# Routed experts: the down weights are loaded from ScalarE's queue instead of SyncE's

## The chip, the cores and the metric

One core of a Trainium2 chip runs the whole program; the metric is the device time of one execution in microseconds (us), here the median of three. One further execution was recorded by the hardware profiler, and all rows below come from it. Engines are called as in the profile: PE is TensorE (PEld its weight loads), DVE VectorE, ACT ScalarE, POOL GpSimd, SP SyncE. A letter q behind a name (SPq, ACTq) means the engine's instruction sequencer: the part that runs register arithmetic, waits for semaphores and issues DMAs.

## The reference

A transformer layer on 2 x 1024 tokens of width 512: pre-norm causal attention, then a pre-norm mixture of experts. The change touches only the routed experts: of 64 experts, each token's four best are run and mixed.

```python
logits = flat @ router_w
_, topk_idx = jax.lax.top_k(logits + router_bias, K)          # K = 4
...
g = jax.nn.silu(jnp.einsum('nd,edf->nef', flat, wg))          # d = 512, f = 128
u = jnp.einsum('nd,edf->nef', flat, wu)
routed = jnp.einsum('ne,nef,efd->nd', comb, g * u, wd)
```

Each expert has two weights that go up (`wg`, `wu`, 256 KB each) and one that comes down (`wd`, 256 KB).

## The kernel before

The 8192 (token, expert) pairs are sorted by expert into tiles of 64 slots, and 192 such tiles are dealt out to eight lanes of 24 tiles each. A lane walks through its 24 tiles in order, so it needs new weights only where the expert changes between two of its tiles. Two lanes make a pair (128 slots, the full partition height), and four pairs, numbered j = 0 to 3, make one round i. There are 24 rounds, so 96 pairs, called pair n with n = 4i + j. Each lane has one buffer for its weights, `lane_w[n]`, with `wg`, `wu` and `wd` side by side: lanes 0 to 3 lie in the tile named `ring`, lanes 4 to 7 in the one named `XT`, and rows of the profile name them so.

The engines work on the pairs like this:

- POOL (`gather_tokens`) gathers the pair's 128 token rows by an indirect DMA.
- PE does, for pair n: `turn_slots(n+1)` (four transposes, L1099), `expert_up(n)` (16 matmuls, L1112), `turn_hidden(n-1)` (one transpose, L1120), `expert_down(n-2)` (four matmuls, L1128).
- ACT does, for pair n: `turned_tokens(n+1)` (copies the turned tokens out of PSUM, L796; `expert_up(n+1)` needs it), `silu(n)` (L801; needs `expert_up(n)`), `store_y(n-3)` (issues two DMAs that write the result rows to memory, L807).
- DVE does `expert_hidden` (L1442), `hidden_turned` (L1448) and `expert_y` (copies a finished pair's result to `yb`, L1454).
- SP loads weights, in the order of its program. For each lane it reads the tile's code with `value_load` (L512), a read of `row_e` in on-chip memory; from it come the expert e and a flag `new`. The DMAs are issued with `cond=new`: without a new expert the issue still takes place and counts on its semaphore, but moves nothing. `load_up` waits until the up matmuls of the lane's previous tile are done (`e_up`), and issues two DMAs (L518); `load_down` waits for the down matmuls of its previous tile (`e_down`) and issues one (L526).

SP's order in a round is: up 0, up 1, down 0, up 2, down 1, up 3, down 2, down 3, and then the next round. Before the loop, SP waits after pair 1 for the last down matmuls of the shared experts (`down_done`, since lanes 4 to 7 reuse their buffer).

Waits are made by a helper, `wait` (L144), which leaves out those against a constant of zero or less.

Of the kernel before, what the change touches and what calls it, by code (L numbers as in the profile page):

```python
# [21 lines left out]
E, F, TOPK = 64, 128, 4  # L22
# [7 lines left out]
LANES = 8  # L30
LANE_TILES = -(-((TOPK * NTOK - E) // SUB + E) // LANES)
SLOTS = LANES * LANE_TILES * SUB
JP = LANES // 2
# [3 lines left out]
EARLY = 2  # L37
# [103 lines left out]
def wait(eng, sem, value):  # L141

    if not (isinstance(value, int) and value <= 0):
        eng.wait_ge(sem, value)  # L144
# [8 lines left out]
def build_block(nc, x, wq, wk, wv, wo, router_w, router_bias, wg, wu, wd, swg, swu, swd, out):  # L153
    ctx = ExitStack()
    with ctx:
# [3 lines left out]
        def sem(name):  # L159
            return ctx.enter_context(nc.semaphore(name))  # L160

        def carve(arena, at, shape, dt=FP32):

            n = 1
            for d in shape[1:]:
                n *= d
            words = n * (2 if dt in (BF16, F16) else 4) // 4
            v = arena[0:shape[0], at:at + words]
            if dt != FP32:
                v = v.bitcast(dt)  # L170
            if len(shape) == 3:
                v = v.rearrange("p (a b) -> p a b", a=shape[1])
            if len(shape) == 4:
                v = v.rearrange("p (a b c) -> p a b c", a=shape[1], b=shape[2])
            return v, at + words
# [77 lines left out]
        row_e = carve(att, 13312, [1, LANES * LANE_TILES], U32)[0]  # L253
# [9 lines left out]
        lane_w = [carve(ring, n * 3 * C * F, [P, 3, C * F])[0] for n in range(4)]  # L263
# [8 lines left out]
        def bank(k, n=BANK):  # L272
            return PS[:, k * BANK:k * BANK + n]
# [76 lines left out]
        experts_in = sem("experts_in")  # L350
# [4 lines left out]
        down_done = sem("down_done")  # L355
# [3 lines left out]
        lane_down_in = [sem(f"lane_down_in{n}") for n in range(LANES)]  # L359
# [9 lines left out]
        e_down = sem("e_down")  # L369
# [24 lines left out]
        for j, (kind, a) in enumerate(jobs):  # L394
            if j >= MIX and kind != "T":
                inner.append([n for _, n in zip(range(INNER[mixed_jobs]), items)])
                mixed_jobs += 1
            else:
                inner.append([])
# [15 lines left out]
        def _(sp):  # L415
# [85 lines left out]
            for n in range(LANES):  # L501
                j, l = n // 2, n % 2
# [3 lines left out]

            def load_up(i, j):

                codes = []
                for n in (2 * j, 2 * j + 1):  # L510

                    code = sp.value_load(row_e[0:1, bass.ds(i * LANES + n, 1)], min_val=0, max_val=2 * E - 1)  # L512
                    e, new = sp.snap(code % E, min_val=0, max_val=E - 1), sp.snap(code // E, min_val=0, max_val=1)
                    codes.append((e, new))

                    wait(sp, e_up, JP * (i - 1) + j + 1)
                    for k, w in enumerate((wg, wu)):
                        sp.dma_start(lane_w[n][:, k, :],  # L518
                                     w[bass.ds(e, 1), :, :].rearrange("o (p c) f -> p (o c f)", c=C),
                                     cond=new).then_inc(lane_up_in[n], 16)  # L520
                return codes

            def load_down(i, j, codes):
                for n, (e, new) in zip((2 * j, 2 * j + 1), codes):
                    wait(sp, e_down, JP * (i - 1) + j + 1)
                    sp.dma_start(lane_w[n][:, 2, :], wd[bass.ds(e, 1), :, :].rearrange("o f d -> f (o d)"),  # L526
                                 cond=new).then_inc(lane_down_in[n], 16)

            def load_pairs(i, first):

                codes = []
                for j in range(JP):
                    if first and j == 2:

                        sp.wait_ge(down_done, 4 * EARLY)
                    codes.append(load_up(i, j))
                    if j:
                        load_down(i, j - 1, codes[j - 1])
                load_down(i, JP - 1, codes[JP - 1])

            sp.wait_ge(experts_in, 16)
            load_pairs(0, True)
            with sp.Fori(1, LANE_TILES) as i:
                load_pairs(i, False)
# [157 lines left out]
        def _(act):  # L702
# [89 lines left out]
            def turned_tokens(n, k):  # L792
                act.wait_ge(xg_turned, n + 1)

                wait(act, e_up, n - 1)
                act.activation(xgt[:, k % 2, :], bank(k % 2), ACT.Copy).then_inc(xgt_ready, 1)  # L796

            def silu(n, k):
                act.wait_ge(e_up, n + 1)
                wait(act, e_hidden, n - 1)  # L800
                act.activation(sg[:, k % 2, :], bank(2 + k % 2, F), ACT.Silu).then_inc(e_silu, 1)  # L801

            def store_y(i, j):
                act.wait_ge(yb_ready, JP * i + j + 1)
                rows = slot_y.rearrange("(j l i q) d -> j l i q d", l=2, i=LANE_TILES, q=SUB)
                for l in range(2):
                    act.dma_start(rows[j, l, bass.ds(i, 1), :, :].rearrange("o q d -> (o q) d"),  # L807
                                  yb[l * SUB:(l + 1) * SUB, j % 2, :]).then_inc(yb_stored[j % 2], 16)

            def expert_pairs(i, first, last):  # L810
                for j in range(JP):
                    n = JP * i + j
                    if not (last and j == JP - 1):
                        turned_tokens(n + 1, j + 1)
                    silu(n, j)
                    if not (first and j < 3):
                        store_y(i if j == 3 else i - 1, (j + 1) % JP if j < 3 else 0)

            turned_tokens(0, 0)
            expert_pairs(0, True, False)  # L820
            with act.Fori(1, LANE_TILES - 1) as i:
                expert_pairs(i, False, False)
            expert_pairs(LANE_TILES - 1, False, True)
            for j in range(1, JP):
                store_y(LANE_TILES - 1, j)
# [701 lines left out]
```

## Time and profile before

| | us |
|---|---|
| median of 3 runs (lowest, highest) | 1316.09 (1315.55, 1320.14) |
| the profiled execution, its own time | 1317.49 |
| span of the profiled execution, first to last instruction | 1315.7 |
| busy in that span: PE, DVE, ACT, POOL | 1191.4, 697.1, 468.1, 354.2 |

The stage of the routed experts begins with the first L1112 at 781.4 us of the span and ends at about 1170; ahead of it lie attention, the router and half of the shared experts, behind it the other half of the shared experts and the mixing of the results. A row of a timeline gives start, duration, engine, line, operation, the tiles written and read, and in brackets the idle time before it and what ended that. In rows of single lines, three durations stand as least, median and greatest, in ns.

### The profile page before, as it was taken

To read this page: it belongs to the slowest core of one execution; us is meant where nothing else is said; L and a number is where in the kernel's file an instruction comes from. 1 tells how busy PE (TensorE), PEld (TensorE's weight loads), DVE (VectorE), ACT (ScalarE), POOL (GpSimd) and SP (SyncE) were. 2 spreads that over 40 slices of the span, in tenths; PEclk is the share of its full clock that TensorE was granted. 3 is DMA by queue.
4 is the path that set the end of the run, shared out by engine and by line. 5 is a ranking of instruction groups with operands and counts; after the bars stand their busy time and mean duration, and the time that the engine had idled before them with its cause. 6 is when DMAs were issued, how large, how long until landed. Compare 5 with 4: busy or idle time off the path is not lost.

```text
span 1315.7 us, 27145 instructions
## 1 busy us (share of the span) xinstructions
PE 1191.4 (91%) x8599; PEld 544.7 (41%) x8599; DVE 697.1 (53%) x1180; ACT 468.1 (36%) x886; POOL 354.2 (27%) x504
## 2 busy tenths in 40 slices
PE   3989799899898998999999778999999998999999
PEld 2544233333333332355344334555444544544443
DVE  5335799989999895567851002332232222326272
ACT  1111388778788788334100001222222221211010
POOL 1000122222222222100247732223222322217460
PEclk9989799999999999999999989999999999999999
DMA  8233323123122120431000057877887698747460
GB/s 212 74 97 96 66 50 63 37 50 59 36 61 48 36 55 2 162 117 43 0 1 1 1 177 262 263 259 250 293 277 246 195 309 304 257 108 229 149 192 32
DMA packets 87891, 170.07 MB, mean 129 GB/s; under 512 B 17172, under 2 KB 19732, under 8 KB 87844
## 3 DMA queue, kind: packets, MB, share of 16 engines
q1 hardware_dynamic: 54708, 99.43, 25.4%
q0 software_dynamic: 14880, 42.04, 11.3%
q10 hardware_dynamic: 18256, 27.96, 6.4%
q8 instruction: 30, 0.49, 0.2%
q14 instruction: 17, 0.14, 0.0%
HBM read 225.13 MB, written 41.50 MB: 203 GB/s over the span
## 4 chain that ended last, share of the span: by engine, by line
PE 53%; DVE 17%; issue 10%; DMA 7%; POOL 6%; SPq 4%; ACT 2%; ACTq 1%; DVEq 0%; POOLq 0%
PE PS L1112 10%; DVE maxes L1183 6%; PE PS L905 6%; PE PS L1081 5%; PE PS L951 5%; PE PS L1128 5%; POOL slot_tokens L669 5%; DVE max_low L1185 4%; PE PS L1001 4%; PE PS L1064 4%; PE PS L844 4%; PE PS L1099 3%; DMA ring<-in_L_ffn_wu_dram 3%; PE PS L929 2%; SPq L518 2%
## 5 line engine op out<-in xcount | busy, mean ns | idle before, releaser
L749 ACT ACTIVATE att<-PS 128x512 f32<-128x512 f32 x576 | 312.5, 595 | 93.5 <-PE PS L929 87.7
L1183 DVE TENSOR_REDUCE maxes<-PS 128x2 f32<-128x128 f32 (+7 forms) x256 | 186.8, 749 | 32.2 <-PE PS L849 31.8
L951 PE MATMUL PS<-att,v_head 128*32 128x256 f32 (+1 forms) x2560 | 180.1, 372 | 0.9 <-POOL att L611 0.9
L844 PE MATMUL PS<-att 48*128 48x512 f16 (+7 forms) x768 | 128.3, 332 | 48.1 <-DVE max_low L1185 24.3
L1064 PE MATMUL PS<-XN,att 128*128 128x512 f16 x768 | 168.4, 381 | 3.5 <-DVE w_att L1454 2.2
L1185 DVE TENSOR_REDUCE max_low<-PS 128x2 f32<-128x1024 f32 x128 | 154.9, 1210 | 11.4 <-PE PS L844 11.0
L1442 DVE TENSOR_TENSOR w_att<-w_att,PS 128x128 f32<-128x128 f32 x96 | 27.6, 288 | 206.4 <-ACT w_att L801 206.4
L796 ACT ACTIVATE w_att<-PS 128x512 f32<-128x512 f32 x96 | 57.2, 597 | 198.5 <-PE PS L1099 198.5
L611 POOL TENSOR_SCALAR_AFFINE_SELECT att<-att 128x512 f32<-128x512 f32 (+1 forms) x96 | 74.9, 787 | 163.6 <-ACT att L749 162.4
L929 PE MATMUL PS<-att 50*128 50x512 f16 (+1 forms) x640 | 113.0, 365 | 4.8 <-ACT att L749 2.6
L844 PEld LDWEIGHTS PS<-att 48*128 48x128 f16 x768 | 37.2, 93 | 189.2 <-DVE maxes L1183 80.2
L1064 PEld LDWEIGHTS PS<-XN,att 128*128 128x128 f16 x768 | 75.1, 98 | 96.3 <-DVE w_att L1454 3.1
L679 POOL DMA_INDIRECT w_att<-xn_rows,idx x96 | 93.4, 972 | 77.2 <-POOL idx L677 74.1
L1081 PE MATMUL PS<-att,XT 128*128 128x512 f32 x256 | 113.5, 604 | 0.0
L1112 PE MATMUL PS<-ring,w_att 128*64 128x256 f32 x768 | 95.1, 390 | 11.2 <-DMA ring<-in_L_ffn_wu_dram 8.9
L1454 DVE COPY w_att<-PS 128x512 f32<-128x512 f32 x96 | 66.4, 692 | 72.1 <-DMA slot_y<-w_att 40.9
L1112 PE MATMUL PS<-XT,w_att 128*64 128x256 f32 x768 | 94.0, 387 | 7.8 <-issue 4.5
L782 ACT ACTIVATE w_att<-PS 128x512 f32<-128x512 f32 x32 | 19.1, 597 | 207.2 <-PE PS L1064 207.2
L951 PEld LDWEIGHTS PS<-att,v_head 128*32 128x32 f32 x2560 | 56.4, 109 | 72.2 <-issue 45.5
L1099 PEld LDWEIGHTS PS<-ident,w_att 128*128 128x128 f32 x384 | 53.6, 209 | 76.2 <-issue 76.2
L697 POOL DMA_INDIRECT ring<-slot_y,small x64 | 65.6, 1025 | 64.5 <-DMA slot_y<-w_att 27.5
L905 PE MATMUL PS<-XT,w_att 128*128 128x512 f32 x160 | 78.9, 635 | 2.8 <-issue 2.8
(145 smaller groups left out, 1221.7 us busy)
## 6 DMA issues: line engine op xcount, KB each, us to landing
ring<-in_L_ffn_wg_dram SPq DMA_DIRECT2D x96, 256.0 KB
ring<-in_L_ffn_wu_dram SPq DMA_DIRECT2D x96, 256.0 KB
ring<-in_L_ffn_wd_dram SPq DMA_DIRECT2D x96, 256.0 KB
XT<-in_L_ffn_wg_dram SPq DMA_DIRECT2D x96, 256.0 KB
XT<-in_L_ffn_wu_dram SPq DMA_DIRECT2D x96, 256.0 KB
XT<-in_L_ffn_wd_dram SPq DMA_DIRECT2D x96, 256.0 KB
slot_y<-w_att ACTq DMA_DIRECT2D x192, 128.0 KB
att<-q_stacks SPq DMA_DIRECT2D x64, 192.0 KB, 3.9
```

Source lines behind the costliest of these rows:

```text
L679: pool.indirect_dma_start(out=xg[:, j, :], out_offset=None, in_=xn2_rows[:, :], in_offset=bass.IndirectOffsetOnAxis(ap=idx[:, j:j + 1], ax ...
L749: act.activation(probs[:, n0 % RING, u * BANK:(u + 1) * BANK], bank((2 * n0 + u) % EXP_BANKS), ACT.Exp, scale=HD ** -0.5 / QK_SCALE ** 2). ...
L844: mm = pe.matmul(bank(at + u, n), q_max[b][rows, t * P:(t + 1) * P], k_max[b][rows, lo:lo + n], start=True, stop=not diagonal)
L905: mm = pe.matmul(bank(banks[j]), w, XT[:, c, g * BANK:(g + 1) * BANK], start=(c == 0), stop=(c == C - 1))
L929: mm = pe.matmul(PS[:, at:at + 2 * qn], k_exp[b][rows, kt * P:(kt + 1) * P], q_exp[b][rows, 2 * q0:2 * (q0 + qn)] .rearrange("p (t h q) -> ...
L951: mm = pe.matmul(PS[32 * r:32 * r + 32, at:at + qn], v_head[b][:, kt, :], probs[:, (NS * b + s) % RING, a:a + qn], start=s in (0, NS0), st ...
L1064: mm = pe.matmul(bank(2 * (n % 2) + k), shared_w[:, 2 * k + w, C * s + c, at:at + P], v[:, c, tokens], start=(c == 0 and w == 0 and v is x ...
L1081: mm = pe.matmul(bank(4 + t % 2), hidden[:, hc, (t % 4) * P:(t % 4 + 1) * P], swd_s[:, hc, :], start=(hc == 0), stop=(hc == HC - 1))
L1099: mm = pe.transpose(PS[:, (k % 2) * BANK + c * P:(k % 2) * BANK + (c + 1) * P], xg[:, j, c:D:C], ident[:, :])
L1112: mm = pe.matmul(PS[l * SUB:(l + 1) * SUB, at:at + 2 * F], xgt[:, j % 2, c * P + l * SUB:c * P + (l + 1) * SUB], lane_w[2 * j + l][:, 0:2, ...
L1183: dve.reduce_max(maxes[b][:, :, t], src, AXX).then_inc(side_read, 1)
L1185: dve.reduce_max(max_low[:, :, t - LOW_TILES], src, AXX).then_inc(side_read, 1)
```

## The change

SP keeps `load_up` alone. ACT gets a `load_down` of its own, with its own `value_load` and its own arithmetic for e and `new`. For pair n it stands after `store_y` and loads the down weights of pair n + 2, behind the same wait on `e_down`. The first two pairs' down weights are issued ahead of ACT's first `turned_tokens`, followed by a wait for `down_done`.

```diff
             def load_up(i, j):
 
-                codes = []
                 for n in (2 * j, 2 * j + 1):
...
-                    codes.append((e, new))
...
-            def load_down(i, j, codes):
-                for n, (e, new) in zip((2 * j, 2 * j + 1), codes):
-                    wait(sp, e_down, JP * (i - 1) + j + 1)
-                    sp.dma_start(lane_w[n][:, 2, :], wd[bass.ds(e, 1), :, :].rearrange("o f d -> f (o d)"),
-                                 cond=new).then_inc(lane_down_in[n], 16)
...
-                    codes.append(load_up(i, j))
-                    if j:
-                        load_down(i, j - 1, codes[j - 1])
-                load_down(i, JP - 1, codes[JP - 1])
+                    load_up(i, j)
...
+            def load_down(i, j):
+                for n in (2 * j, 2 * j + 1):
+                    code = act.value_load(row_e[0:1, bass.ds(i * LANES + n, 1)], min_val=0, max_val=2 * E - 1)
+                    e, new = act.snap(code % E, min_val=0, max_val=E - 1), act.snap(code // E, min_val=0, max_val=1)
+
+                    wait(act, e_down, JP * (i - 1) + j + 1)
+                    act.dma_start(lane_w[n][:, 2, :], wd[bass.ds(e, 1), :, :].rearrange("o f d -> f (o d)"),
+                                  cond=new).then_inc(lane_down_in[n], 16)
+
             def expert_pairs(i, first, last):
                 for j in range(JP):
...
                     if not (first and j < 3):
                         store_y(i if j == 3 else i - 1, (j + 1) % JP if j < 3 else 0)
-
+                    if j + 2 < JP:
+                        load_down(i, j + 2)
+                    elif not last:
+                        load_down(i + 1, j + 2 - JP)
+
+            act.wait_ge(experts_in, 16)
+            for j in range(2):
+                load_down(0, j)
+            act.wait_ge(down_done, 4 * EARLY)
             turned_tokens(0, 0)
```

## Rows read from the trace of the kernel before

**Rows 1.** Busy time by stretch: steady routed pairs; counts, granted clock, DMA share, GB/s

```profile
800.50:1167.20 366.70, 352.49 (x2289) 181.92 (x2288) 107.59 (x274) 79.67 (x183) 100.43 (x174) 1.00 0.79 256
```

**Rows 2.** Timeline of PE, 911 to 923 us: three pairs' up matmuls

```profile
911.50 1.95 PE L1112 MATMUL PS<-ring,w_att 128*64 128x256 f32 x16
...
915.33 1.95 PE L1112 MATMUL PS<-ring,w_att 128*64 128x256 f32 x16
...
917.46 1.08 PE L1128 MATMUL PS<-XT,w_att 128*64 128x512 f32 x4
...
919.37 1.95 PE L1112 MATMUL PS<-XT,w_att 128*64 128x256 f32 x16
```

**Rows 3.** Waits of PE, 800.5 to 1167.2 us: total, times, longest

```profile
PE PS L1112 <- DMA ring<-in_L_ffn_wu_dram: 8.9, 8, 2.4
PE PS L1112 <- DMA XT<-in_L_ffn_wu_dram: 2.5, 4, 1.2
```

**Rows 4.** The chain that ended last, 998 to 1013 us: start, duration, what

```profile
997.78 0.45 PE PS L1128 x2
...
998.25 0.07 SPq L526
...
998.65 0.25 issue
...
999.02 0.59 SPq L512
...
1000.37 0.35 SPq L518
...
1001.38 0.06 SPq L512
...
1001.47 0.28 SPq L512
...
1002.30 0.04 issue
...
1002.41 0.33 SPq L518
...
1002.84 5.11 DMA ring<-in_L_ffn_wu_dram
```

**Rows 5.** Timeline of SP, 904.8 to 921 us: one round's weight issues

```profile
904.86 0.08 SPq L518 DMA_DIRECT2D ring<-in_L_ffn_wg_dram  x1
...
910.57 0.34 SPq L518 DMA_DIRECT2D XT<-in_L_ffn_wg_dram  x1
...
920.68 0.09 SPq L518 DMA_DIRECT2D ring<-in_L_ffn_wg_dram  x1
```

**Rows 6.** Timeline of ACT: 780 to 830, 904 to 920, and 1150 to 1180 us

```profile
780.69 1.09 ACT L796 ACTIVATE w_att<-PS 128x512 f32<-128x512 f32 x2 [45.39 <-PE PS L1099]
...
797.73 0.28 ACT L801 ACTIVATE w_att<-PS 128x128 f32<-128x128 f32 x1 [4.67 <-PE PS L1112]
...
913.57 0.28 ACT L801 ACTIVATE w_att<-PS 128x128 f32<-128x128 f32 x1 [1.37 <-PE PS L1112]
913.82 1.13 ACTq L807 DMA_DIRECT2D slot_y<-w_att  x2
915.43 0.60 ACT L796 ACTIVATE w_att<-PS 128x512 f32<-128x512 f32 x1 [1.58 <-PE PS L1099]
917.32 0.28 ACT L801 ACTIVATE w_att<-PS 128x128 f32<-128x128 f32 x1 [1.29 <-PE PS L1112]
...
1164.08 0.28 ACT L801 ACTIVATE w_att<-PS 128x128 f32<-128x128 f32 x1 [1.29 <-PE PS L1112]
```

**Rows 7.** ACT's instructions on L807: count, duration in ns

```profile
L807 ACTq DMA_DIRECT2D slot_y<-w_att x192: 473/488/620, 797.7 to 1173.3; - x192
```

**Rows 8.** ACT's instructions on L144, 800 to 1160 us: count, duration in ns

```profile
L144 ACTq EVENT_SEMAPHORE  x157: 17/17/17, 804.1 to 1158.4; - x157
L144 ACTq ALU_OP  x22: 35/35/35, 802.5 to 1141.1; - x22
```

More of the change, by code:

```diff
@@ L520, in load_up @@
                                      cond=new).then_inc(lane_up_in[n], 16)
-                return codes
-            def load_down(i, j, codes):
-                for n, (e, new) in zip((2 * j, 2 * j + 1), codes):
-                    wait(sp, e_down, JP * (i - 1) + j + 1)
-                    sp.dma_start(lane_w[n][:, 2, :], wd[bass.ds(e, 1), :, :].rearrange("o f d -> f (o d)"),
-                                 cond=new).then_inc(lane_down_in[n], 16)
             def load_pairs(i, first):
-                codes = []
                 for j in range(JP):
```

## The prediction

> **What bounds the kernel now.** I read the busy time by stretch first. In the steady part of the routed pairs PE is busy 352 of 367 us at the full granted clock, while the 16 DMA engines are busy 79% of the time [rows 1]. So PE sets the pace and something makes it wait now and then. The timeline of PE gives the pace: from one pair's first up matmul to the next is 915.33 - 911.50 = 3.83 us where nothing is late, and 4.04 us for the pair after [rows 2]. The waits of PE name what is late: up weights (`wu`), 12 waits of 11.4 us together [rows 3].
>
> The chain of waits says why they are late. PE's wait for a `wu` at 1008 us goes back to a DMA issued at 1002.84; before it stands not a wait but SP's own queue: one lane's register work and issues after another, from 998.25, where SP was released by down matmuls that ended at 998.23 [rows 4]. So SP stood in its last `load_down` of a round, waiting for the newest down matmuls, and only then began the next round's up loads, whose buffers had been free for some 5 us (last read by the pair four before, so until 1008 - 15.3 + 1.95 = 994.7 at the latest). The timeline of SP shows the same from its side: a round, from lane 0's `wg` to the next lane 0's, took 920.68 - 904.86 = 15.82 us [rows 5], against 4 x 3.83 = 15.3 us that PE needs for four pairs. SP and PE run at almost one pace, and each burst of new experts makes SP late.
>
> ACT's own pace, from `silu` to `silu`, is that of the whole loop: pair 3's begins at 797.73, pair 94's at 1164.08 [rows 6], 91 steps of 4.026 us. So waiting costs 4.026 - 3.83 = 0.20 us a pair, 91 x 0.20 = 18 us in all. That is the most that a better order of loads can give back here (1.4% of 1317.5).
>
> **What the change removes.** SP loses eight issues a round and the wait for `e_down`. An issue with nothing to load takes about 0.08 us, one that loads 0.33 to 0.44 [rows 4, 5], and in the round shown three of the eight lanes load (910.57 and two more like it) [rows 5]: 5 x 0.12 + 3 x 0.38 = 1.7 us with gaps of 0.04. SP keeps `value_load` and the arithmetic, as the up loads need them. Its round falls to about 15.8 - 1.7 = 14.1 us and loses its wait as well, so up weights are asked for as soon as their buffer is free. I cost the up waits at nothing after the change: a load asked for at the end of a pair's up matmuls has three pairs, 11.5 us, to land, and the slow one above took 5.11 [rows 4]. If that cover were gone, the 18 us stay.
>
> The row of the chain gives 5.11 us from an issue to the landing, while an issue takes 0.33 [rows 4]. The Trainium skill, DMA: Bandwidth & Descriptors, section "Issuing engines are not separate DMA queues", says that DMAs started on several engines end up on the same 16 DMA engines, and that starting them elsewhere saves only the issuing sequencer's time, small beside the transfer. By that rule nothing is won but issue time, and the sum would be 0 in place of -18 us, if the transfers themselves are late; by the row, SP's queue is what came late. Which of them holds decides only if ACT stays off the path.
>
> **What the change adds to ACT.** ACT's sequencer runs its program in order, so the time from one `silu` to the next can't be less than the sum of what its sequencer does for a pair:
>
> - From the start of a `silu` to the end of the second store issue: 913.57 to 914.95, 1.38 us; four neighbours give 1.28 to 1.38 [rows 6]. I take 1.34. The issues themselves are 0.49 us each [rows 7].
> - Then an ALU step of 0.035 and a semaphore wait of 0.017 [rows 8] with gaps of 0.04 [rows 4]: 0.12. A loop branch every fourth pair, with its gap of 0.25 as on SP [rows 4] some 0.4 us: 0.10 a pair. A second semaphore wait, and handing two ACTIVATEs to the engine, which no row shows: between 0.03 and 0.2, taken as 0.10. The ACTIVATEs' own 0.60 and 0.28 us I leave out: the store's issue begins 0.25 us after `silu` does, before its 0.28 us are over [rows 6], so the sequencer doesn't wait for them. If it did, 0.5 us more.
> - New, twice: a lane's register work. On SP it takes from 1001.38 to 1002.41, 1.03 us [rows 4]; then the issue, 0.08 without a load, and 0.33 as on SP or 0.49 as ACT's stores, taken as 0.41, with one [rows 4, 5, 7]; and a gap of 0.04. With three lanes of eight loading: 1.03 + 0.04 + 5/8 x 0.08 + 3/8 x 0.41 = 1.27 us, and 2.54 for the two.
>
> Sum: 1.34 + 0.12 + 0.10 + 0.10 + 2.54 = **4.20 us** a pair, over PE's 3.83 and over today's 4.026. Below, the bound is the least of each term with 1.03 for a lane's work (1.28 + 0.12 + 0.10 + 0.03 + 2 x 1.24 = 4.0 us), unless ACT does that work faster than SP. Above, it is the 0.59 us that a lane's read took at 999.02 against 0.28 at 1001.47 [rows 4], in every lane, with 0.49 for each issue (5.0 us). I take 4.20, near the lower end, as most rows of SP look like the lane at 1001.38.
>
> Work hides the rest. The wait for `e_down` on ACT is for pair n-2's down matmuls: these begin 2.13 us after pair n's up matmuls do (917.46 against 915.33) and last 1.08 [rows 2], while ACT comes to the wait only after `silu(n)`, two stores and a lane's reading, some 2.4 us after the up matmuls end. So it finds it passed. Behind it in ACT's queue stand the copy for pair n + 2 and the next `silu`; were it to bind, PE and DVE wait too, 1 us a pair at most. A down weight asked for in step n is used in step n + 4, more than two steps later, 8 us or more, against 5.11 for the slow load [rows 4]. Before the loop, ACT is idle for 45 us ahead of its first copy [rows 6], which hides the first four lanes' loads (4 x 1.5 us). The first rounds' loads change places; I take that as 0, with 2 us to either side.
>
> ACT's lag also has to eat up its lead. The copy for the pair at 919.37 is done at 916.03 [rows 2, 6], 3.3 us early; at 0.37 us a pair more than PE needs, that is used up after nine pairs, and from then on PE waits for ACT. Counted on ACT itself nothing is to be taken off: pair 94's `silu` comes 91 x 4.20 = 382 us after pair 3's in place of 366.4. That is **+16 us**, and the tail after it stays as it is: 1317.5 + 16 = 1333.5 for the profiled execution. Its time stands 1.4 us above the median of the runs shown, so against that: **1332 us**, 1.2% slower.
>
> **The rivals.** Each 0.01 us of ACT's time for a pair, T, is worth 0.91 us, and 0.5%, about what a measurement of this kernel can tell from no change, is 6.6 us or 0.07 us of T.
>
> - *ACT becomes the bound* (T above 4.10): 1323 to 1356 us. For it: every term but two stands in a row, and T would have to be 0.1 us lower. Against: ACT's register work is priced by SP's rows, as ACT has no such read now. Chance 0.68.
> - *Nothing to measure* (T from 3.95 to 4.10, or ACT hidden and the transfers as late as now): 1309 to 1323, about 1316. For it: the two terms without a row, and DMA engines busy for 79% of the time [rows 1]. Chance 0.18. The rule of the Trainium skill above (same page, same section) would come out here: issue time moved from one sequencer to another, transfers as before.
> - *Faster* (T below 3.95): ACT's register work takes under 0.92 us a lane, or overlaps the ACTIVATEs' waits better than I think; then PE's 3.83 and a rest of late weights set the pace, and up to 18 us come back: 1298 to 1309 us. It decides from T = 4.026 on downwards. For it: SP's queue is clearly late now, and the removal is real. Against: my sum must be 0.25 us a pair too high. Chance 0.14.
>
> At the far end of the first, T is 4.5 or more because ACT's reads are slow or wait for its ACTIVATEs: 1360 us and above, with 0.07 of the 0.68.
>
> **How the numbers follow.** The predicted time is that of the first case at T = 4.20. Faster by over 0.5% has 0.14, within 0.5% 0.18, slower by over 0.5% 0.68. The range goes down to 1311, which takes in nearly all of the case without a change, and up to 1356 (T about 4.46): about 0.12 is left out below it and 0.07 above.
>
> **What would show it.** After the change, `silu` to `silu` on ACT should be near 4.2 us and even, longer where lanes load; ACT's sequencer should have no idle time ahead of its copies, so that its copy for a pair begins right after its last down issue; PE should wait for that copy (L1112 or its weight load, by ACT) in nearly every pair, 0.3 us or so, and hardly ever for `wu`. SP should idle on `e_up`. The lanes' register work on ACT should measure 1.0 to 1.1 us. I am wrong if that is under 0.9; if PE still waits for DMAs as now; or if copies still wait for PE's transposes in most pairs, which would say that ACT was never the bound.

## The result: 2.7% slower, and the profile after

The changed kernel takes 1351.96 us (median of 10 runs, 1349.16 to 1354.71), the kernel before 1316.93 us beside it (10 runs, 1311.45 to 1320.14): a ratio of 1.0267, with a 95% interval from 1.0248 to 1.0286. The prediction had the sign and the engine that becomes the bound, but 16 us where 35 came. The profiled execution took 1353.39 us, its span is 1351.6 us.

In the steady part of the routed pairs, the windows show the same work spread over more time (this row answers to [rows 1], with the same columns):

```profile
801.40:1199.00 397.60, 353.41 (x2272) 178.35 (x2271) 99.56 (x272) 69.66 (x182) 100.87 (x174) 1.00 0.75 235
```

PE is busy for 353 us as before, at the same full granted clock, but the stretch has grown by 31 us and the DMA engines' share has fallen from 0.79 to 0.75. PE's work did not become dearer, and the transfers hardly: the 16 engines were busy for about 0.79 x 366.7 = 290 us before and 0.75 x 397.6 = 298 us now, for the same 93 to 94 MB. Something else holds both up. The waits of PE in that stretch (total, times, longest) name it; they answer to [rows 3]:

```profile
PE PS L1115 <- ACT w_att L782: 43.9, 85, 1.2
```

The waits for `wu` are gone. In their place PE waits for ACT's copy of the turned tokens (L782, L796 before) ahead of nearly every pair, 0.52 us on average. SP in turn now waits for PE:

```profile
SPq L516 <- PE PS L1115: 106.6, 84, 2.4
```

ACT's timeline shows what its sequencer does in the meantime. First the `silu` of pair 3 and of pair 94, which answer to [rows 6], then two pairs from the middle; ACTq rows are DMA issues, and "x2" groups two with whatever lies between them:

```profile
799.52 0.28 ACT L787 ACTIVATE w_att<-PS 128x128 f32<-128x128 f32 x1 [3.88 <-PE PS L1115]
...
905.13 0.60 ACT L782 ACTIVATE w_att<-PS 128x512 f32<-128x512 f32 x1 [3.90 <-PE PS L1102]
905.39 0.52 ACTq L793 DMA_DIRECT2D slot_y<-w_att  x1
905.63 0.27 ACT L787 ACTIVATE w_att<-PS 128x128 f32<-128x128 f32 x1
906.08 0.48 ACTq L793 DMA_DIRECT2D slot_y<-w_att  x1
907.72 1.23 ACTq L802 DMA_DIRECT2D ring<-in_L_ffn_wd_dram  x2
909.43 0.60 ACT L782 ACTIVATE w_att<-PS 128x512 f32<-128x512 f32 x1 [3.53 <-PE PS L1131]
909.85 0.51 ACTq L793 DMA_DIRECT2D slot_y<-w_att  x1
909.93 0.27 ACT L787 ACTIVATE w_att<-PS 128x128 f32<-128x128 f32 x1
910.53 0.48 ACTq L793 DMA_DIRECT2D slot_y<-w_att  x1
912.34 1.47 ACTq L802 DMA_DIRECT2D XT<-in_L_ffn_wd_dram  x2
913.98 0.60 ACT L782 ACTIVATE w_att<-PS 128x512 f32<-128x512 f32 x1 [3.78 <-PE PS L1102]
...
1198.66 0.27 ACT L787 ACTIVATE w_att<-PS 128x128 f32<-128x128 f32 x1
```

From pair 3 to pair 94 it is 1198.66 - 799.52 = 399.1 us, so T, the time from one `silu` to the next, is 4.386 us, where it was 4.026. That makes 91 x 0.36 = 32.8 us; pair 3 comes 1.8 us later than before, and the tail behind pair 94 is 1.3 us longer (1351.6 - 1198.66 against 1315.7 - 1164.08). Together 35.9 us, the difference of the two spans.

The idle time in brackets before each copy says "PE", but read on: the copy at 909.43 comes right behind the last down issue, which ended at 908.94. The chain of waits has no wait in this stretch of ACT's queue, only work and the gaps between instructions:

```profile
906.08 0.48 ACTq L793
906.59 0.05 ACTq L798
906.67 0.30 ACTq L798
...
907.10 0.17 ACTq L798
...
907.36 0.26 ACTq L802
...
907.72 0.11 ACTq L802
...
907.86 0.06 ACTq L798
907.94 0.28 ACTq L798
...
908.50 0.24 ACTq L802
...
908.84 0.10 ACTq L802
...
909.43 0.61 ACT w_att L782
...
910.08 1.95 PE PS L1115 x16
```

Register work for one lane, its issue, register work for the next, its issue, the loop branch, the copy, and then at once PE's up matmuls, which were waiting for it. In this stretch ACT's sequencer is the bound.

Why 4.39 and not 4.20? These are means over the 91 pairs, with the terms bounded as in the prediction: a lane's register work runs from its first address step to its issue, and each issue has the gap behind it.

| part of a pair on ACT, us | predicted | measured |
|---|---|---|
| stores, handing on of both ACTIVATEs, waits, loop branch | 1.66 | 1.70 |
| register work of the first lane | 1.03 | 1.27 |
| register work of the second lane | 1.03 | 1.00 |
| the two issues, with the gaps priced beside them | 0.48 | 0.42 |
| sum | 4.20 | 4.39 |

The other three lines together come out 0.05 us below the prediction; the first lane is 0.24 us above it. Of these, 0.19 us lie in one instruction, the read of the lane's code (L798): 0.47 us on average, where the prediction's lane had 0.28 [rows 4]. Two pairs' reads, first and second lane each; durations as least, median, greatest in ns, then the time:

```profile
L798 ACTq TENSOR_LOAD <-att x1: 491/491/491, 911.1 to 911.1; - x1
L798 ACTq TENSOR_LOAD <-att x1: 282/282/282, 912.8 to 912.8; - x1
L798 ACTq TENSOR_LOAD <-att x1: 484/484/484, 915.5 to 915.5; - x1
L798 ACTq TENSOR_LOAD <-att x1: 273/273/273, 916.9 to 916.9; - x1
```

Over the stage the second read takes 0.29 us on average. The first begins 0.1 us after the issue of two result stores has ended (911.01 in the timeline above), the second 1.3 to 2.0 us after. In 83 of the 91 pairs the first read is over 0.35 us; the one at 906.67 in the chain above, 0.30 us, is one of the eight others. That made three theories: the stores' data, on their way out of on-chip memory, hold up the read; or whatever else runs at that moment does, DVE's copy into `yb` for instance; or the read is not it and the register work as a whole is simply slow on ACT.

### The profile page after: what moved, and what is told of

It reads as the page before. It is cut to its first block, busy times and chain, and to the rows that moved or that the text cites. A ratio compares the mean times of both kernels' runs of the same rounds, so it can differ in the third digit from the quotient of the medians.

```text
span 1351.6 us, 28093 instructions
## 1 busy us (share of the span) xinstructions
PE 1195.9 (88%) x8599; PEld 542.8 (40%) x8599; DVE 690.3 (51%) x1180; ACT 458.2 (34%) x887; POOL 355.4 (26%) x504
## 4 chain that ended last, share of the span: by engine, by line
PE 43%; DVE 16%; ACTq 13%; issue 12%; POOL 6%; DMA 4%; ACT 4%; SPq 1%; DVEq 0%; POOLq 0%
PE PS L1115 7%; DVE maxes L1186 6%; PE PS L908 5%; PE PS L1084 5%; PE PS L954 5%; POOL slot_tokens L655 5%; ACTq L798 4%; DVE max_low L1188 4%; PE PS L1004 4%; ACTq L793 4%; PE PS L1067 4%; ACTq L802 4%; PE PS L847 3%; PE PS L1131 3%; PE PS L932 2%
## 5 line engine op out<-in xcount | busy, mean ns | idle before, releaser
L782 ACT ACTIVATE w_att<-PS 128x512 f32<-128x512 f32 x96 | 57.2, 597 | 382.0 <-PE PS L1131 191.0
L663 POOL COPY idx<-small 128x1 uint32 (+1 forms) x96 | 17.7, 185 | 234.0 <-PE PS L1102 227.4
```

## The experiments

All were timed against the kernel before on the same chip, unless a single run is named (medians of before: 1316.8 to 1316.9 us, and 1320.9 beside the narrow stores).

### The down loads ahead of the stores

```diff
-                    if not (first and j < 3):
-                        store_y(i if j == 3 else i - 1, (j + 1) % JP if j < 3 else 0)
                     if j + 2 < JP:
                         load_down(i, j + 2)
                     elif not last:
                         load_down(i + 1, j + 2 - JP)
+                    if not (first and j < 3):
+                        store_y(i if j == 3 else i - 1, (j + 1) % JP if j < 3 else 0)
```

> ACT issues the down loads ahead of the stores instead of behind them; nothing else moves. In the changed kernel the first of a pair's two reads of the codes takes 0.47 us on ACT and the second 0.29. Theory A, the first read is slow because it stands right behind the issue of two stores: it falls to about 0.29, ACT's time for a pair from 4.39 to about 4.2 us, and the kernel from 1352 to about 1335 us. Rival B, the first read is slow because ACT has just handed two ACTIVATEs to the engine, or simply as the first: it stays at 0.47 or more and the kernel at about 1352 us.

Measured: 1340.92 us, ratio 1.0176 [1.0131, 1.0222]. T is 4.31, the first read 0.39 us on average in place of 0.47, the second 0.28. So neither forecast came true. The order of the program is worth something, but the previous pair's stores can still be under way when the reads come: of the reads that began 0.25 to 0.5 us after the end of a store's issue 57% were over 0.35 us, of those from 0.75 to 1 us 19%, and from 1.75 us on none. The profiled execution is 12.7 us shorter than that of the changed kernel. Of this, 6 us lie in the stage. The stage also began 4.6 us earlier, which is no effect of the edit as far as can be seen: over all runs but the one with narrow stores it begins between 776.6 and 782.0 us. The last 1.9 us lie behind the stage. The run points to the stores, and settles nothing.

### Half of the down loads on ACT

SP keeps the down loads of the first two pairs of a round, in the old way; ACT takes those of the last two.

```diff
+                    codes.append(load_up(i, j))
+                    if j in (1, 2):
+                        load_down(i, j - 1, codes[j - 1])
...
                     if j + 2 < JP:
                         load_down(i, j + 2)
-                    elif not last:
-                        load_down(i + 1, j + 2 - JP)
```

> ACT loads the down weights of pairs 2 and 3 of a round only; SP keeps those of pairs 0 and 1, as before the change. Theory A, ACT's sequencer is the bound of the changed kernel and SP's late queue that of the kernel before: ACT needs 4.39 us in two of four pairs and about 1.7 in the others, 3.05 on average against the 3.83 of PE, and its lead of 3.3 us covers two slow pairs in a row; SP loses the wait that ends its round. PE's waits for up weights mostly vanish: 1300 to 1308 us. Rival B, the transfers themselves are late: PE waits for up weights as before, about 1316 us. Rival C, any pair over 3.83 us on ACT costs: 24 rounds x 2 x 0.56 = 27 us over the best case, about 1327 us.

Measured: 1305.38 us, ratio 0.9926 [0.9900, 0.9951], with T at 3.876. PE's waits:

```profile
PE PS L1124 <- ACT w_att L795: 2.1, 5, 1.0
PE PS L1124 <- DMA XT<-in_L_ffn_wu_dram: 0.6, 1, 0.6
```

So SP's lateness was what kept the kernel before from PE's pace: four issues and two pairs' waits less a round bring back most of it, without a change in what is transferred. ACT carries its half, since only two of its four steps a round have the register work and the issues.

### One read more, one read fewer

Two kernels on the changed one: an unused read of the second lane's code more a pair, and a single read for both lanes (the second lane then gets the first lane's down weights).

```diff
                     code = act.value_load(row_e[0:1, bass.ds(i * LANES + n, 1)], min_val=0, max_val=2 * E - 1)
                     e, new = act.snap(code % E, min_val=0, max_val=E - 1), act.snap(code // E, min_val=0, max_val=1)
+                    if n % 2:
+                        act.value_load(row_e[0:1, bass.ds(i * LANES + n, 1)], min_val=0, max_val=2 * E - 1)
```

> As the changed kernel, with one more read of a code for each pair, whose value is not used. Theory A, ACT's sequencer is the bound with no slack: the read and its register steps take 0.45 to 0.5 us, and 94 of them make the kernel 42 to 47 us slower, about 1396 us. Rival B, ACT has slack or the bound lies in the DMAs: 1352 to 1360 us.

Measured, one run: 1401.87 us, T 4.926. The second lane's register work grew by 0.55 us (read, range arithmetic and gaps), a little more than expected, and T by 0.54: it came out whole. PE's waits took it up:

```profile
PE PS L1117 <- ACT w_att L782: 92.1, 89, 1.5
```

```diff
+                code = act.value_load(row_e[0:1, bass.ds(i * LANES + 2 * j, 1)], min_val=0, max_val=2 * E - 1)
+                e, new = act.snap(code % E, min_val=0, max_val=E - 1), act.snap(code // E, min_val=0, max_val=1)
                 for n in (2 * j, 2 * j + 1):
-                    code = act.value_load(row_e[0:1, bass.ds(i * LANES + n, 1)], min_val=0, max_val=2 * E - 1)
-                    e, new = act.snap(code % E, min_val=0, max_val=E - 1), act.snap(code // E, min_val=0, max_val=1)
```

> As the changed kernel, but ACT reads and works out one code for a pair and uses it for both lanes, so the second lane's down weights are those of the first lane's expert; issues and waits stay. Theory A, the register work of two lanes is what makes ACT the bound: its time for a pair falls by one lane's work, 1.03 us, from 4.39 to about 3.4, below the 3.83 of PE, and the kernel falls to 1298 to 1308 us, under the one before. Rival B, the issues of the loads or the transfers on ACT's queue are what costs: 1340 us or more. Rival C, late transfers of up weights remain: about 1316 us.

Measured: 1299.44 us, ratio 0.9877 [0.9828, 0.9926], T 3.838: PE's own pace. One lane's read and its arithmetic decide between 2.7% slower and 1.2% faster. Both runs together show that ACT's sequencer is the bound and has no slack in the changed kernel.

### DVE's copy cut to an eighth

```diff
-                dve.tensor_copy(yb[:, j % 2, :], bank(4 + j % 2)).then_inc(yb_ready, 1)
+                dve.tensor_copy(yb[:, j % 2, 0:64], bank(4 + j % 2, 64)).then_inc(yb_ready, 1)
```

> As the changed kernel, but DVE's copy of a finished pair's result writes 64 of the 512 columns, so the rest of every stored row is stale; ACT's program is the same. In the changed kernel 85% of ACT's slow reads of a code (over 0.35 us) fall on that copy, and 9% of the quick ones. Theory A, a read of on-chip memory waits while DVE writes that long row: the first read falls from 0.47 to about 0.3 us, ACT's time for a pair from 4.39 to about 4.2, and the stage from the first to the last up matmuls from 417.6 to about 401 us, the kernel to about 1335. Rival B, the read is slow because the stores' issue stands right ahead of it: 0.47 us and 1352 us as before.

Measured: 1349.11 us, ratio 1.0244 [1.0221, 1.0266], T 4.390, the first read 0.48 us on average, over 0.35 us in 80 of 91 pairs. The copy itself fell from 0.69 to 0.22 us. DVE's copy only happens to run at the same time; that theory falls.

### Stores cut to a sixteenth

The stores move 32 of 512 columns, 8 KB in place of 128 KB. The memory they write to is filled ahead, which costs time before the stage, so that only the stage compares.

```diff
-                    act.dma_start(rows[j, l, bass.ds(i, 1), :, :].rearrange("o q d -> (o q) d"),
-                                  yb[l * SUB:(l + 1) * SUB, j % 2, :]).then_inc(yb_stored[j % 2], 16)
+                    act.dma_start(rows[j, l, bass.ds(i, 1), :, 0:32].rearrange("o q d -> (o q) d"),
+                                  yb[l * SUB:(l + 1) * SUB, j % 2, 0:32]).then_inc(yb_stored[j % 2], 16)
```

> As the changed kernel, but each store moves 32 of a row's 512 columns, so most of the stored result is not the experts'; the number of issues, their order and the waits stay. The memory that the stores write is filled with other numbers during attention, so only the stage's time is to be compared, not the kernel's. In all kernels so far a read of a code is slow (over 0.35 us) only if it starts less than 1.5 us after the issue of a store of results has ended, on ACT and on SP. Theory C, the store's data in flight out of on-chip memory hold the read up: with 8 KB a store in place of 128 KB the first read falls from 0.47 to about 0.3 us, ACT's time for a pair from 4.39 to about 4.2, the stage from the first to the last up matmuls from 417.6 to about 401 us. Rival B, the issue of a store just ahead does it, whatever it moves: 0.47 us and 417.6 us as before.

Measured: 1401.7 us for the kernel, which says nothing of the stage. The stage, from the first to the last up matmul, takes 403.3 us in place of 417.6, with T at 4.215. All its reads, in the changed kernel and then in this one:

```profile
L798 ACTq TENSOR_LOAD <-att x155: 272/298/782, 850.9 to 1189.7; - x155
```

```profile
L801 ACTq TENSOR_LOAD <-att x181: 274/284/303, 850.4 to 1238.5; - x181
```

No read is over 0.303 us any more; first lanes take 0.288 on average, second ones 0.280. On SP it is the same: 12 of its 177 reads were over 0.35 us in the changed kernel, and none is here. The store issues still take 0.50 us each, so it is their data that the read meets, not their issue. Nor is it transfers in general: the weight loads are as before, and in the changed kernel only 1 of the 68 reads on ACT that began 1.5 us or more after a store's issue was slow. And T is 4.215, within 0.02 us of the predicted 4.20: with the read at the price of the prediction, the sum comes out.

### Both codes of a pair in one word

DVE packs the codes of a pair's two lanes into one word when it works them out, and the sequencer reads once a pair and takes it apart. Nothing is left out. It was tried on ACT with the change, on SP without the change, and on both with half of the down loads on ACT.

```diff
+            step(dve.scalar_tensor_tensor(out=packed[i24, :], in0=code[i24, 1:LANES:2], scalar=float(2 * E),
+                                          in1=code[i24, 0:LANES:2], op0=ALU.mult, op1=ALU.add))
...
-                for n in (2 * j, 2 * j + 1):
-                    code = act.value_load(row_e[0:1, bass.ds(i * LANES + n, 1)], min_val=0, max_val=2 * E - 1)
+                both = act.value_load(row_p[0:1, bass.ds(i * JP + j, 1)], min_val=0, max_val=4 * E * E - 1)
+                for n, code in ((2 * j, both % (2 * E)), (2 * j + 1, both // (2 * E))):
```

> As the changed kernel, but DVE packs the codes of a pair's two lanes into one word and ACT reads that once for the pair; the arithmetic for both experts stays, nothing is left out. Theory A, ACT's sequencer time sets the pace: one read with its register steps less, some 0.5 us, and 0.1 us of unpacking more: 4.39 becomes about 4.0 us a pair, a little over PE's 3.83: 1310 to 1322 us. Rival B, one lane's whole work goes, as with one code for both lanes: 1300 us. Rival C, arithmetic costs as much as the read: 1340 us or more.

Measured: 1305.82 us, ratio 0.9929 [0.9902, 0.9955], T 3.908 (in the profiled execution, which took 1311.31 us), a little better than the lowest that I expected. PE waits for ACT's copy 12 times, 5.4 us together.

> The kernel before, with all down loads on SP and nothing on ACT, but the two codes of a pair packed into one word and read once. Theory A, SP is late because of its register work: its round falls from 15.8 to about 14.2 us and most of PE's waits go: 1300 to 1306 us. Theory B, SP is late mainly because it waits for the newest down matmuls at the end of each round: most waits stay, 1310 to 1316 us. Rival C, the transfers are late: 1316 us.

Measured: 1310.68 us, ratio 0.9947 [0.9927, 0.9968], T 3.951. The waits for `wu` have gone from 11.4 us [rows 3] to 6.3:

```profile
PE PS L1113 <- DMA ring<-in_L_ffn_wu_dram: 5.3, 4, 2.0
PE PS L1113 <- ACT w_att L797: 2.3, 3, 0.9
PE PS L1113 <- DMA XT<-in_L_ffn_wu_dram: 1.0, 2, 0.6
```

Cheaper register work alone gives back 6 us, about a third of the 18 that SP costs. Even with less work, SP's round still ends with the wait for the newest down matmuls, and SP now waits for down matmuls longer (total, times, longest; first the kernel before, then this one):

```profile
SPq L526 <- PE PS L1128: 16.6, 21, 3.2
```

```profile
SPq L527 <- PE PS L1129: 58.1, 29, 3.5
```

That this wait is what is left of SP's lateness is argued from the order of the program; the split above takes it away, but four issues with it.

> ACT loads the down weights of pairs 2 and 3 only, and both engines read packed codes, one word for a pair. Theory: with SP's round and ACT's slow pairs both well under PE's pace, what is left is PE's own 3.83 us a pair: 1298 to 1304 us, at or under the 1305 of the version without packing. Rival, the rest of the waits there (373.6 us from first to last up matmuls against 365.4 without any) are late transfers: 1305 us again.

Measured: 1302.52 us (1300.46 to 1303.32), ratio 0.9888 [0.9868, 0.9907], T 3.845: the fastest of the versions that leave nothing out, 1.1% under the kernel before. The windows and PE's only wait:

```profile
800.00:1150.00 350.00, 348.80 (x2286) 178.43 (x2287) 105.69 (x274) 74.57 (x182) 100.47 (x174) 1.00 0.81 267
```

```profile
PE PS L1125 <- ACT w_att L796: 1.2, 1, 1.2
```

PE is busy for 348.8 of 350 us; what is left to gain in this stage by the order of loads is about 1 us. Its interval and that of half the loads without packing overlap (up to 0.9907, from 0.9900), so the packing's own share on top of the split isn't well separated.

## Why the prediction was right in kind and short in size

- *SP's queue is what is late, and PE's waits for `wu` come from it:* right. With all down loads on ACT those waits vanish, and with half of them there the kernel runs at 3.876 us a pair where PE needs 3.83 [rows 2]. The 18 us put on them were about right: in the split with packing the medians differ by 14.4.
- *The rule against the change.* The Trainium skill, DMA: Bandwidth & Descriptors, section "Issuing engines are not separate DMA queues", says that starting DMAs on several engines saves only the sequencer's time to start them, usually small beside the transfer. No transfer was sped up here (290 and 298 us of busy engines, above), which agrees with the rule. But it was the issuing sequencer, with its register work, that set the pace: with the same bytes, the half on ACT gave -0.7% and the whole +2.7%.
- *SP idles on `e_up`:* right, 106.6 us in 84 waits. Its round of 4 x 4.39 = 17.5 us has some 4.6 us of idle time, so about 13 us of work, under the 14.1 predicted.
- *The sequencer does not wait for the ACTIVATEs:* right. The store's issue at 905.39 begins 0.26 us after the copy at 905.13 does, before the `silu` of 905.63 has begun.
- *The wait for `e_down` is found passed on ACT:* right; the step that holds it (the first of L802) takes 0.24 to 0.28 us in all 192 lanes.
- *PE waits for the copy in nearly every pair:* right, 85 times, 0.52 us in place of the 0.3 or so.
- *The terms without a row* (handing on, second wait; 0.10) and the other small ones: 1.70 for 1.66 us. The issues were 0.42 for 0.48, as a third of the lanes load and not three of eight, and a loading one on ACT takes less than the 0.41 put on it. That these misses nearly cancel is luck.
- **"New, twice: a lane's register work" at 1.03 us: the step that failed.** It held for the second lane (1.00) and not for the first (1.27), of which 0.19 us is the read; the 1.0 to 1.1 us that a lane was to measure on ACT did not show there. I wrote that "most rows of SP look like the lane at 1001.38". That was true of SP, but the lane at 999.02 with a read of 0.59 us [rows 4] was not a rarity to be put into the upper bound: it told when a read is slow. ACT's stores stand beside both rows in the trace of before:

```profile
997.20 1.14 ACTq L807 DMA_DIRECT2D slot_y<-w_att  x2
...
1001.02 1.13 ACTq L807 DMA_DIRECT2D slot_y<-w_att  x2
```

The slow read began 0.68 us after a pair's store issues had ended (998.34). The fast one of 1001.47 came 3.1 us after them, and the next stores were only being issued. On SP, reads meet the stores by chance; behind `store_y` in ACT's own program, the first read meets them every time, and was slow in 83 of 91 pairs. From 4.20 to 4.39 this is 91 x 0.19 = 17 us, of the 20 us between the predicted 1333.5 and the 1353.39 of the profiled execution. The other 3 us are the ends: pair 3 came 1.8 us later and the tail is 1.3 us longer, where I had nothing with 2 us to either side. What makes them isn't settled; a tail of that size is within what the runs show, as it takes 150.6 to 153.1 us over them.

## What to carry to other kernels

Before DMAs are moved to a compute engine's queue, add up everything that its sequencer does in one turn of the loop, register work first, and compare the sum with the pace of the engine that sets the end: here SP's queue stood at 15.8 us a round against PE's 15.3, ACT's rose from far below to 4.39 a pair against 3.83 with all of the work moved, and with half of it moved both stayed under PE on average. When the price of an operation has an outlier in the trace, look at what ran beside it and whether the new place has that neighbour always, before it goes into a bound. Where values are read one by one into registers, pack them: one read fewer a pair was worth 46 us where ACT's queue was the bound, and 6 us on SP, where moving half of the loads was worth 11.

## What the runs showed of the hardware

A sequencer's read of one word in on-chip memory takes 0.28 us, and 0.47 us on average (at times up to 0.78 on ACT) right behind the issue of a 128 KB store out of on-chip memory. After the change, 83 of the 91 reads on ACT that began within 0.25 us of the end of a store's issue were over 0.35 us, and 1 of the 42 that began 1.5 to 1.75 us after it. On SP in the kernel before, half of those within 0.5 us were slow, and none from 1.25 us on. With stores of 8 KB none was. That the stores' data are the cause is shown by that run; whether the read waits at the memory or on its way there is open.
